# The 16 dense rows of a 400-row top layer: from four fp32 products to four fp32r products over a stack of head and tail parts

**Profile.** The page is one execution under the profiler, slowest core; times in us unless marked ns, Lnnn a source line. Parts: engine busy times, 40 slices in busy tenths (PEclk is TensorE's granted clock), DMA queues, the critical chain, the costliest instruction groups (busy, mean ns, idle before and its releaser), DMA issues.

```text
span 693.2 us, 10582 instructions
## 1 busy us (share of the span) xinstructions
PE 670.3 (97%) x2757; PEld 494.8 (71%) x2757; DVE 591.0 (85%) x2025; ACT 368.6 (53%) x1088; POOL 422.7 (61%) x396
## 2 busy tenths in 40 slices
PE   3899899999999999999999999999999999999998
PEld 3857676777777777777778777777776777778583
DVE  7669999999999999999992799989999999999300
ACT  2446364675656555756560464666465655656202
POOL 6457987737888787558885488545453545555400
PEclk8899999999999999999999999999999999999899
DMA  8723332002333310013331120002222212000000
GB/s 164 285 49 79 83 82 73 2 1 74 91 79 81 88 43 4 0 50 79 80 88 47 44 69 4 2 17 77 81 79 77 72 39 79 1 0 2 0 1 0
DMA packets 31274, 39.27 MB, mean 57 GB/s; under 512 B 11256, under 2 KB 16525, under 8 KB 30958
## 3 DMA queue, kind: packets, MB, share of 16 engines
q1 hardware_dynamic: 25280, 36.66, 17.9%
q0 software_dynamic: 4352, 1.12, 2.0%
q10 hardware_dynamic: 1582, 0.82, 0.8%
HBM read 10.09 MB, written 0.00 MB: 15 GB/s over the span
## 4 chain that ended last, share of the span: by engine, by line
PE 82%; DVE 12%; DMA 3%; issue 1%; SPq 1%; ACT 0%; DVEq 0%; ACTq 0%
PE y_ps L477 19%; PE y_ps L478 18%; PE y_ps L479 18%; PE acc L459 12%; DVE prod L779 7%; PE z_ps L493 5%; PE g_ps L486 4%; DMA g_sum<-in_L_rec_W 2%; PE y_ps L601 2%; DVE x_tail L753 1%; DVE z L757 1%; SPq L332 1%; DMA rep<-in_tbl 1%; DVE w_tail L717 1%; PE y_ps L542 1%
## 5 line engine op out<-in xcount | busy, mean ns | idle before, releaser
L779 DVE SCALAR_TENSOR_TENSOR prod<-y_ps,x_p,prod 128x128 f32<-128x128 f32 x1600 | 435.4, 341 | 35.7 <-PE y_ps L479 32.3
L930 ACT ACTIVATE prod<-y_ps,x_p 128x128 f32<-128x128 f32 x768 | 219.0, 368 | 245.4 <-PE y_ps L479 242.7
L477 PE MATMUL y_ps<-w_head,x_head 128*128 128x512 f32 (+1 forms) x640 | 301.3, 471 | 6.3 <-DVE prod L779 6.3
L478 PE MATMUL y_ps<-w_tail,x_head 128*128 128x512 f32 (+1 forms) x640 | 249.8, 390 | 0.0
L479 PE MATMUL y_ps<-w_head,x_tail 128*128 128x512 f32 (+1 forms) x640 | 248.8, 389 | 0.0
L388 POOL TENSOR_TENSOR prod<-prod 128x896 f32<-128x896 f32 x64 | 135.9, 2124 | 163.4 <-DVE prod L779 162.9
L378 POOL DMA_INDIRECT emb<-in_tbl,idx x136 | 136.9, 1007 | 50.6 <-issue 30.2
L477 PEld LDWEIGHTS y_ps<-w_head,x_head 128*128 128x128 f32 x640 | 120.4, 188 | 61.7 <-DVE prod L779 25.4
L478 PEld LDWEIGHTS y_ps<-w_tail,x_head 128*128 128x128 f32 x640 | 120.6, 188 | 42.1 <-issue 20.1
L479 PEld LDWEIGHTS y_ps<-w_head,x_tail 128*128 128x128 f32 x640 | 120.2, 188 | 26.1
L459 PE MATMUL acc<-z_ring,w_tiles 128*128 128x512 f32 x192 | 97.8, 593 | 0.0
(11 more groups left out here) (99 smaller groups left out, 324.5 us busy)
## 6 DMA issues: line engine op xcount, KB each, us to landing
rep<-x_sb SPq DMA_DIRECT2D x273, 78.0 KB
g_sum<-in_L_rec_W SPq DMA_DIRECT2D x2, 2496.0 KB, 12.6
rep<-x_sb SPq DMA_DIRECT2D x46, 64.0 KB
emb<-in_tbl,idx POOLq DMA_INDIRECT x136, 2.7
rep<-x_sb SPq DMA_DIRECT2D x90, 22.0 KB
rep<-x_sb SPq DMA_DIRECT2D x15, 58.0 KB
rep<-in_W_top SPq DMA_DIRECT2D x1, 768.0 KB, 4.7
z_ring<-in_L_rec_W SPq DMA_DIRECT2D x1, 760.5 KB, 5.1
```

The costliest lines, as they stand in the source:

```text
L477: pe.matmul(dst, head, wh, start=True, stop=False)
L478: pe.matmul(dst, head, wt, start=False, stop=False)
L779: nc.vector.scalar_tensor_tensor(lane, src, x0_scalar(t, j), lane, ALU.mult, ALU.add).then_inc(dve_done, 1)
L930: nc.scalar.activation(prod[:, t % 2, i], y_ps[(t * BANKS + k) % SLOTS][:, m * H:(m + 1) * H], ACT.Copy, scale=x0_scalar(t, j)).then_inc(a ...
```

**Starting point.**

| | us |
|---|---|
| median of 3 runs | 695.62 (694.57 to 696.34) |
| profiled execution | 695.06 |
| its span | 693.2 |
| TensorE matmul busy | 670.3 (97%) |
| VectorE busy | 591.0 (85%) |
| GpSimd busy | 422.7 (61%) |
| ScalarE busy | 368.6 (53%) |

**Computes.**

```python
e = jnp.stack([tbl_f[ids[:, f]] for f in range(39)], axis=1)      # 512 x 39 x 16
def cin(X0, Xi, W, b):
    return einsum('hjk,bjd,bkd->bhd', W.reshape(H, F0, Fi), X0, Xi) + b[None, :, None]
# Xi = cin(...) three times with 128 outputs each; z = concat of Xi.sum(axis=2)
h = jnp.concatenate([z, dense_ctx], axis=1)                        # 512 x 400
h = jnp.maximum(h @ W_top1 + b_top1, 0.0)                          # 512 x 512
h = jnp.maximum(h @ W_top2 + b_top2, 0.0)                          # 512 x 256
y = h @ W_top3                                                     # 512 x 1
```

**Change tried.** The dense rows of the weight and the dense inputs are split into a head (the value as fp32r keeps it) and a tail (the value less its head). The weight's parts lie in a new tile `wd_stack` as head, tail, head at partitions 0, 32 and 64, with zeros between; the inputs' parts lie in `z_stack`, as head, head, tail at the same partitions. One fp32r matmul over 80 rows then adds head by head, tail by head and head by tail. GpSimd clears `wd_stack` after the first gathers; ScalarE writes the weight's heads at the end of tile 62 and VectorE its tail in tile 63, between banks 1 and 3. After the last tile ScalarE writes two heads of the inputs in place of one copy, and VectorE their tail.

```diff
+        wd_stack = sb("wd_stack", [3 * STACK, N], F32R)
+        dense_stack = z_stack
...
-        dense_t = rep[0:16, 0, 7, :]
...
                 gather(0, f)
+            nc.gpsimd.memset(wd_stack[:].bitcast(F32), 0.0).then_inc(wd_zeroed, 1)
             pool.wait_ge(emb_turned, PARTS)
...
             def top1(m, t, **flags):
-                rhs = (z0[:], z1[:], z2, dense_t)[t]
-                w = wt1[0:16, 3, m * P:(m + 1) * P] if t == 3 else wt1[:, t, m * P:(m + 1) * P]
+                if t == 3:
+                    rows = 2 * STACK + 16
+                    return pe.matmul(h1_ps[m][:], wd_stack[0:rows, m * P:(m + 1) * P], dense_stack[0:rows], start=False,
+                                     stop=False)
+                rhs = (z0[:], z1[:], z2)[t]
+                w = wt1[:, t, m * P:(m + 1) * P]
...
-            pe.wait_ge(dense_made, 1)
+            pe.wait_ge(wd_tailed, 1)
+            pe.wait_ge(dense_tailed, 1)
             for m in range(4):
                 top1(m, 3)
             g_product(TILES - 1)
...
+                    if t == TILES - 1 and k == 2:
+                        dve.wait_ge(wd_headed, 2)
+                        nc.vector.tensor_tensor(wd_stack[STACK:STACK + 16], wt1[0:16, 3], wd_stack[0:16].bitcast(F32),
+                                                ALU.subtract).then_inc(wd_tailed, 1)
+            dve.wait_ge(dense_headed, 2)
+            nc.vector.tensor_tensor(dense_stack[2 * STACK:2 * STACK + 16], turn_x0[0:16, :], dense_stack[0:16].bitcast(F32),
+                                    ALU.subtract).then_inc(dense_tailed, 1)
...
+                if t == TILES - 2:
+                    act.wait_ge(ld_top, 16 * 4)
+                    act.wait_ge(wd_zeroed, 1)
+                    for i in (0, 2):
+                        nc.scalar.activation(wd_stack[STACK * i:STACK * i + 16], wt1[0:16, 3], ACT.Copy).then_inc(wd_headed, 1)
                 if t == TILES - 1:
                     act.wait_ge(dense_turned, 1)
-                    nc.scalar.activation(dense_t, turn_x0[0:16, :], ACT.Copy).then_inc(dense_made, 1)
+                    act.wait_ge(l0_summed, STEPS)
+                    for i in range(2):
+                        nc.scalar.activation(dense_stack[STACK * i:STACK * i + 16], turn_x0[0:16, :],
+                                             ACT.Copy).then_inc(dense_headed, 1)
```

More of the change, by code:

```diff
@@ L255, in build @@
         z0_biased = sem("z0_biased")
-        dense_turned, dense_made = sem("dense_turned"), sem("dense_made")
+        dense_turned, dense_headed, dense_tailed = sem("dense_turned"), sem("dense_headed"), sem("dense_tailed")
+        wd_zeroed, wd_headed, wd_tailed = sem("wd_zeroed"), sem("wd_headed"), sem("wd_tailed")
         h1_summed, h1_made, h2_summed, h2_made, y_summed, y_made = (
```

**Forecast.** The prediction took the dense rows, then GpSimd's sum, to bound tile 63's product and so the end: 1.95 us less 0.4 us for VectorE gives about 1.55 us gain, 694.1 us, 80% range 693.0 to 695.4.

**Effect.** Run time went down by 0.53%.

| | before | after |
|---|---|---|
| median of 10 runs each, us | 695.7 (694.57 to 698.04) | 692.49 (689.29 to 696.09) |
| ratio after / before | | 0.9947, 95% interval 0.9928 to 0.9966 |
| profiled execution, us | 695.06 | 691.13 |
| its span, us | 693.2 | 689.3 |

The change made the kernel 0.53% faster by this ratio (it is not the quotient of the two medians, which is 0.9954). The forecast was 694.1 us, in a range of 693.0 to 695.4, and most likely "within 0.3%": the gain that it forecast was too small.

The account below looks back on a forecast made before the run.

Parts of the forecast that it names:

- the direct way: From last bank to tile 63's product: at most 1.95 us gained, less 0.4 us for later VectorE work, about 1.55 us.
- the change acts on the path that sets the end: After the last tile, eight fp32 dense matmuls (3.70 us) precede tile 63's product; four fp32r ones save at least 2.1 us on TensorE.
- GpSimd's sum becomes the new limit: Tile 63's product also needs GpSimd's sum, ending at 652.00, so at most some 1.95 us can be gained.
- VectorE's new operation in the last tile costs 0.4 us: Weight's tail takes 0.6 to 0.7 us in a 0.30 us wait, moving VectorE, GpSimd and the product 0.4 us later.
- the inputs' tail and the weight's heads come in time: Inputs' tail done by 649.0, ahead of 650.38; ScalarE's weight heads fall in idle time.
- the strongest rival: New work in tiles 62 and 63 delays the last banks 2 us or more, eating the whole gain: 696.2 us.
- all behind the product moves up and stays as long as it was: Everything from tile 63's product to the end hangs on that product; no separate gain was forecast for it.

**Why the prediction was wrong: the direct way was nearly right, the clock was left out.**

**That the change acts on the path that sets the end: right.** The product of the last tile started 7.53 us after TensorE's last bank before the change and 5.62 us after it.

**That GpSimd's sum becomes the new limit: right.** The four fp32r products took 1.49 us in place of 3.70, and TensorE then idled 0.72 us until GpSimd's sum was there. With the dense products left out altogether the product came no sooner, 5.62 us after the last bank. The most that the direct way can give was put at 1.95 us and measured 1.91.

**That VectorE's new operation in the last tile costs 0.4 us: mis-sized, it cost nothing.** The operation took 0.71 us, near the 0.6 to 0.7 forecast. But VectorE's 19 remaining products then took 5.00 us in place of 5.44: what the timeline shows as one unbroken stretch had slack in it, since they ended 0.91 us after TensorE's last bank before and 0.93 us after it with the change. GpSimd began 1.08 us after the last bank, against 1.05 before. So the direct gain was 1.91 us and not 1.55.

**That the inputs' tail and the weight's heads come in time: right.** The inputs' tail was written by 649.94 and wanted at 650.93. The weight's heads were written by 641.50, before ScalarE's next bank at 641.84 and VectorE's tail at 642.71.

**That the new work might push the last banks back by 2 us or more, the strongest rival: it did not.** The second traces of both kernels reached the end of the last bank at 646.22 before and 646.23 after.

**That all behind the product moves up and stays as long as it was: wrong, and this is the step that failed.** The prediction said that everything to the end hangs on that product, and gave what comes behind it no term in its sum. The main cause of the measured outcome is TensorE's clock. Before, TensorE ran eight fp32 matmuls on 16 rows for 3.70 us; the granted clock fell from 2.4 to 1.2 GHz 0.6 us behind them (in a second trace while they still ran), and stayed there into the third layer's 78 sums, which took 20.14 us. In both traces of the changed kernel they took 17.10 us, at 2.4 GHz throughout. With the old fp32 products merely widened to 128 rows, by zeros in the weight, the kernel took 692.93 us against 696.32 for the kernel before in the same set of runs, a ratio of 0.9946 (0.9925 to 0.9967), as good as the change's 0.9947 (0.9928 to 0.9966); from trace to trace, the sums took 3.04 us less and the way to the product, without the pauses at the switches of row count, 0.29 us less. With the change's products put back to fp32 on 16 rows, and all else of it kept, the sums took 18.54 us and no gain clear of noise was left (0.9993, 0.9969 to 1.0018).

**The sum, mended.** The direct way gives 1.91 us. The fall cost 3.04 us in the first trace of the kernel before, 3.00 in the second (28.95 us from the last bank to the sums' end, against 25.95 for the same work at full clock: 7.52 to the product, and 18.43 from its start to the sums' end as in the changed kernel) and 1.44 in the changed kernel with 16-row products put back (18.54 against 17.10). Together 3.35 to 4.95 us, read from single traces. The medians moved by 3.2 us in the first set of runs (695.7 to 692.49) and 4.8 us in a second set (695.85 to 691.03). The forecast of 1.55 us was the direct part alone.

**What the profile of before had to say on it.** The 78 sums, 20.14 us, could have been held against the same sums over the first half of the samples, which come in groups. A group of the kernel before in the timeline:

```profile
360.35 2.32 PE L493 MATMUL z_ps<-g_sum,w_tiles 128*128 128x256 f32 x10
```

Ten in 2.32 us, the last of them 0.38 long, is one start every (2.32 - 0.38) / 9 = 0.216 us, so 78 in a row take 77 x 0.216 + 0.38 = 17.0 us. Also the page's row of the granted clock dips to 8 in one slice near the end, which the changed kernel's does not.

The Trainium skill, page "TensorE: Matmul & The Clock Gate", section "Part 1: The HAM clock gate", says that the clock follows how busy TensorE has been of late and that activity is what releases it. The traces show the clock at 0.50 and at 1.00 of 2.4 GHz. If "busy" is taken as the profile's busy time, the traces differ from that rule: TensorE was busy for 2.00 of 2.00 us in each stretch before the fall.

**Left open.** That the clock falls behind 16-row fp32 products is seen in three traces only, two of the kernel before and one of the changed kernel with such products. The changed kernel may not be free of it either: its executions with a mean granted clock of 0.993 took 689.29 to 690.34 us, those with 0.988 took 692.74 to 696.09 us, and where the clock fell in the latter no trace shows. Widening the products to 128 rows also took away the pauses at the switches of row count, so that the rows alone did it is argued. Whether 16-row fp32r products would bring the clock down as fp32 ones do, or an idle time of 3.7 us, wasn't tried.

**What to carry to other kernels.**

A run of matmuls that use few of the array's rows can cost more than its own time: here 3.70 us of 16-row work ahead of a dense stage cost that stage up to 3.0 us more, and padding the weight to 128 rows with zeros, which lengthened nothing, won 0.5%. Read the granted clock stage by stage, and hold one long stage against an equal one elsewhere, before taking a stage's duration as fixed. When shortening a step on the path, find the next release first (here GpSimd's sum): it capped the direct gain at 1.9 us however short the step became.

**What the runs showed of the hardware that was not expected.**

- The granted clock fell to one half with TensorE's matmuls busy without a pause: in the second trace of the kernel before, 0.78 over 652 to 654 us, in the midst of 16-row fp32 matmuls (2.00 us busy of 2.00). As many matmuls of as many columns on 128 rows, seven eighths of them zeros in the weight, left it at 1.00, and so did an idle time of 1.65 us in the one trace that has it.
- A switch between 128-row and 16-row matmuls costs a pause: the way to the product was 7.53 us with 16 rows and 7.24 us with 128, for the same count of instructions, 0.29 us (0.08 us of it at the first switch and 0.20 at the second, by the matmuls' starts). The weight loads at both switches waited 0.76 us in the first trace of before, where the others of these products waited 0.24.
- The mean clock of a run says little of what a fall cost. The second trace of the change had a granted clock of 0.61 over 10 to 22 us and reached its last bank at 646.23; the second trace of before had 1.00 there and reached it at 646.22. A fall near 72 us was dearer. Behind an idle time of TensorE of 1.9 us, which all eight traces have, the first trace of the change had a clock of 0.50 over 72 to 74 us, and from the matmul behind that idle time to the next product of `x_p` it took 7.67 us; the second trace of the change, at full clock, took 6.08 us. The kernel before with its products over 128 rows has this fall too, the other six traces don't.

The two stretches, first and second trace of the change:

```profile
70.68 0.50 PE L481 MATMUL y_ps<-w_head,x_head 128*128 128x512 f32 x1 [1.92 <-DVE prod L788]
...
78.35 0.70 PE L490 MATMUL g_ps<-x_blk,x_p 128*128 128x320 f32 x2
```

```profile
71.11 0.50 PE L481 MATMUL y_ps<-w_head,x_head 128*128 128x512 f32 x1 [1.93 <-DVE prod L788]
...
77.19 0.70 PE L490 MATMUL g_ps<-x_blk,x_p 128*128 128x320 f32 x2
```
